# Two cross-attention layers and a grouped one: another order of loads and splits in the opening, other engines for queries 4 to 7, eight matmuls on zeros

### What does this kernel compute?

```python
def _cross_attention(q_in, kv_in, wq, bq, wk, bk, wv, bv, wo, bo, bias_k, bias_v):   # H=16 heads of K=128
    qh = (q_in @ wq + bq).reshape(b, q_len, H, K)
    kh = (kv_in @ wk + bk).reshape(b, t, H, K)        # t = 256 context rows, D = 256 features
    vh = (kv_in @ wv + bv).reshape(b, t, H, K)
    kh = jnp.concatenate([kh, jnp.broadcast_to(bias_k, (b, 1, H, K))], axis=1)
    vh = jnp.concatenate([vh, jnp.broadcast_to(bias_v, (b, 1, H, K))], axis=1)
    weights = jax.nn.softmax(jnp.einsum('bqhk,bthk->bhqt', qh, kh) / scale, axis=-1)
    ctx = jnp.einsum('bhqt,bthk->bqhk', weights, vh).reshape(b, q_len, H * K)
    return ctx @ wo + bo
...
x = x + _cross_attention(_layer_norm(x), ctx, ...)    # layer 1
x = x + _cross_attention(_layer_norm(x), ctx, ...)    # layer 2
x = x + gelu(_layer_norm(x) @ w_fc1 + b_fc1) @ w_fc2 + b_fc2
...
# then grouped attention: 32 heads of 8 over 8 key/value heads, with a mask, out projection, residual
x = layer_norm(x + grouped_attention(x, ctx, mask) @ Wo + bo)
```

### Which lines change?

The first load (context and key weights of set 0, 512 KB) becomes two, the second with the key weights of head 1; the host lays these weights out by head. `small` (x, identity, columns) goes from ScalarE's queue to third place on SyncE's. Loads of sets 1 to 3 and of the first query and output weights are cut and ordered anew; set 3 is split like sets 1 and 2 (key half by ScalarE and VectorE, value half by ScalarE and POOL). Values 0 are computed in two halves with the turning of x between. Eight matmuls on a tile of zeros stand at TensorE's start. In the grouped part, the queries of heads 4 to 7 are made by one VectorE addition and two POOL operations in place of four ScalarE activations and four VectorE operations.

```diff
-        return [G + 3]
+        return [G + 3] if G else []
-HALVED = (1, 2)
+WARM = 8
+HALVED = (1, 2, 3)
...
-            sp.dma_start(first[:, :], first_d).then_inc(first_in, 16)
+            sp.dma_start(first[:, 0:FIRST], first_d[:, 0:FIRST]).then_inc(first_in, 16)
+            sp.dma_start(first[:, FIRST:], first_d[:, FIRST:]).then_inc(first_in1, 16)
+            sp.dma_start(small[:, :], small_d).then_inc(small_in, 16)
             sp.dma_start(wkv[0][:, half:NKV], wkv_d[0][:, half:NKV]).then_inc(wv0_in, 16)
             load_wq(0)
             sp.dma_start(wkv[1][:, 0:half], wkv_d[1][:, 0:half]).then_inc(wk1_in, 16)
+            sp.dma_start(wkv[1][:, half:NKV], wkv_d[1][:, half:NKV]).then_inc(wv1_in, 16)
+            sp.dma_start(wkv[0][:, NKV:NPKV], wkv_d[0][:, NKV:NPKV]).then_inc(row0_in, 16)
             load_wq(1)
-            sp.dma_start(wkv[0][:, NKV:NPKV], wkv_d[0][:, NKV:NPKV]).then_inc(row0_in, 16)
-            sp.dma_start(wkv[1][:, half:NPKV], wkv_d[1][:, half:NPKV]).then_inc(wkv_in[1], 16)
+            sp.dma_start(wkv[1][:, NKV:NPKV], wkv_d[1][:, NKV:NPKV]).then_inc(wkv_in[1], 16)
             sp.dma_start(wkv[2][:, 0:half], wkv_d[2][:, 0:half]).then_inc(wk2_in, 16)
             sp.dma_start(wkv[2][:, half:NPKV], wkv_d[2][:, half:NPKV]).then_inc(wkv_in[2], 16)
+            sp.dma_start(wkv[0][:, 0:half], wkv_d[3][:, 0:half]).then_inc(wk3_in, 16)
             load_wq(2)
-            load_wkv(3)
-            for G in range(RAW_QO):
+            load_wo(0)
+            sp.wait_ge(v_done, 1)
+            sp.wait_ge(vrow_ready, 1)
+            sp.dma_start(wkv[0][:, half:NPKV], wkv_d[3][:, half:NPKV]).then_inc(wkv_in[0], 16)
+            for G in range(1, RAW_QO):
                 load_wo(G)
... POOL
+            pool.memset(zeros[:, :].bitcast(F32), 0.0).then_inc(zeroed, 1)
+                if J == 1:
+                    pool.wait_ge(row0_in, 16)
+                    value_row(0)
                 value_row(J)
-            pool.wait_ge(row0_in, 16)
-            value_row(0)
+            pool.wait_ge(rest_sum, 1)
+            pool.tensor_copy(QT[:, 4:KVH, :], q_rest).then_inc(rest_hi, 1)
+            pool.wait_ge(rest_hi, 1)
+            lower = slice(P // 2, P)
+            pool.tensor_tensor(QT[lower, 4:KVH, :], q_rest[lower], QT[lower, 4:KVH, :].bitcast(F32),
+                               ALU.subtract).then_inc(rest_lo, 1)
... ScalarE
-            act.dma_start(small[:, :], small_d).then_inc(small_in, 16)
-                if G < LAST:
+                if 0 < G < LAST:
                     output_weights_hi(G)
                 if G == 0:
                     value_weights_hi(2)
+                    key_weights_hi(3)
...
                 if G == 0:
                     turned_out(G)
+                    output_weights_hi(G)
+                    value_weights_hi(3)
-                if k == 0:
-                    for j in range(4, KVH):
-                        grouped_query_hi(j)
... VectorE
+            dve.wait_ge(gq_done, query_place(KVH - 1)[2])
+            dve.tensor_tensor(q_rest, Ob[:, :].rearrange("p (k q) -> p k q", k=4),
+                              over_columns(cols[:, C_GQ + 4:C_GQ + KVH], 4, Q), ALU.add).then_inc(rest_sum, 1)
             for k in range(KVH):
-                if k == 0:
-                    for j in range(4, KVH):
-                        grouped_query_lo(j)
... TensorE
-            pe.wait_ge(first_in, 16)
+            pe.wait_ge(zeroed, 1)
+            for _ in range(WARM):
+                pe.matmul(Sb[0][:, :], zeros[:, 0:P], zeros[:, :], start=True, stop=True)
             first_keys()
             pe.wait_ge(wv0_in, 16)
-            first_values()
+            first_values(0)
             turn_x(0)
+            first_values(1).then_inc(v_done, 1)
             query(0)
```

More of the change, by code:

```diff
@@ L123, in build @@
         cT = first[:, 0:KC * S].rearrange("p (k t) -> p k t", k=KC)
-        wk0 = first[:, KC * S:]
+        wk0 = first[:, KC * S:].rearrange("p (h k c) -> p h k c", h=HG, k=KC)
+        FIRST = KC * S + KC * K
         cTh, cTl = sb("cTh", [P, KC, S], F32R), sb("cTl", [P, KC, S], F32R)
@@ L149, in build @@
         minus_half = sb("minus_half", [P, 1])
+        zeros = sb("zeros", [P, 512], F32R)
         kvn, kn_hi = sb("kvn", [P, TC, KVW]), sb("kn_hi", [P, TC, KVH * HD], F32R)
@@ L168, in build @@
         values_flat = values[:, :, :, :].rearrange("p j t c -> p (j t c)")
+        q_rest = values_flat[:, 0:4 * Q].rearrange("p (k q) -> p k q", k=4)
         gPT = [values_flat[:, (i + 1) * NPT:(i + 2) * NPT].rearrange("p (t c) -> p t c", t=TC) for i in range(2)]
@@ L187, in build @@
         PTb_flat = PTb[:, :, :, :].rearrange("p a b q -> p (a b q)")
-        small_in, first_in, rows_in = sem("small_in"), sem("first_in"), sem("rows_in")
+        zeroed = sem("zeroed")
+        small_in, first_in, first_in1, rows_in = sem("small_in"), sem("first_in"), sem("first_in1"), sem("rows_in")
         mask_in, gmask_in = sem("mask_in"), sem("gmask_in")
@@ L195, in build @@
         wv0_in, wk1_in, wk2_in, row0_in = sem("wv0_in"), sem("wk1_in"), sem("wk2_in"), sem("row0_in")
+        wv1_in, wk3_in = sem("wv1_in"), sem("wk3_in")
         wk_hi, wk_lo = sem("wk_hi"), sem("wk_lo")
@@ L217, in build @@
         gq_done, gq_hi, gq_lo = sem("gq_done"), sem("gq_hi"), sem("gq_lo")
+        rest_sum, rest_hi, rest_lo = sem("rest_sum"), sem("rest_hi"), sem("rest_lo")
         g_scored, g_masked, g_exp, g_turned = sem("g_scored"), sem("g_masked"), sem("g_exp"), sem("g_turned")
@@ L281, in load_wkv @@
             def load_wkv(J):
[L283 to L289, removed]
+                if J - RAW_KV in HALVED:
+                    sp.wait_ge(wk_lo, J - RAW_KV)
+                sp.wait_ge(wkv_lo, J - RAW_KV)
                 sp.wait_ge(vrow_ready, J - RAW_KV + 1)
@@ L496, in key_weights_hi @@
             def key_weights_hi(J):
-                act.wait_ge((wk1_in, wk2_in)[J - 1], 16)
-                act.activation(wkvh[J][:, 0:KC * GC], wkv[J][:, 0:KC * GC], ACT.Copy).then_inc(wk_hi, 1)
+                act.wait_ge((wk1_in, wk2_in, wk3_in)[J - 1], 16)
+                act.activation(wkvh[J % SPLIT_KV][:, 0:KC * GC], wkv[J % RAW_KV][:, 0:KC * GC],
+                               ACT.Copy).then_inc(wk_hi, 1)
             def value_weights_hi(J):
-                act.wait_ge(*landed(J))
-                act.activation(wkvh[J][:, KC * GC:NKV], wkv[J][:, KC * GC:NKV], ACT.Copy).then_inc(wkv_hi, 1)
+                if J == 1:
+                    act.wait_ge(wv1_in, 16)
+                else:
+                    act.wait_ge(*landed(J))
+                act.activation(wkvh[J % SPLIT_KV][:, KC * GC:NKV], wkv[J % RAW_KV][:, KC * GC:NKV],
+                               ACT.Copy).then_inc(wkv_hi, 1)
             def weights_hi(J):
@@ L763, in key_weights_lo @@
                 dve.wait_ge(wk_hi, J)
-                dve.tensor_tensor(wkvl[J][:, 0:KC * GC], wkv[J][:, 0:KC * GC], wkvh[J][:, 0:KC * GC].bitcast(F32),
-                                  ALU.subtract).then_inc(wk_lo, 1)
+                dve.tensor_tensor(wkvl[J % SPLIT_KV][:, 0:KC * GC], wkv[J % RAW_KV][:, 0:KC * GC],
+                                  wkvh[J % SPLIT_KV][:, 0:KC * GC].bitcast(F32), ALU.subtract).then_inc(wk_lo, 1)
             key_weights_lo(1)
@@ L784, in _ @@
                         (key_lo if kind == "K" else value_out)(J)
-                if G < LAST:
+                if 0 < G < LAST:
                     output_weights_lo(G)
+                if G == 0:
+                    key_weights_lo(3)
                 for kind, J in mid:
@@ L789, in _ @@
                         (key_lo if kind == "K" else value_out)(J)
+                if G == 0:
+                    output_weights_lo(G)
                 if G == NG:
@@ L920, in first_keys, with first_values @@
             def first_keys():
-                for h in range(HG):
+                for h, landed_h in enumerate((first_in, first_in1)):
+                    pe.wait_ge(landed_h, 16)
                     for kc in range(KC):
-                        ins = pe.matmul(Kb[:, h, :], wk_at(wk0, kc, h), cT[:, kc, :], start=(kc == 0), stop=(kc == KC - 1))
+                        ins = pe.matmul(Kb[:, h, :], wk0[:, h, kc, :], cT[:, kc, :], start=(kc == 0), stop=(kc == KC - 1))
                 ins.then_inc(k_done, 1)
[L927 to L933, removed]
+            def first_values(t):
+                for kc in range(KC):
+                    ins = pe.matmul(Vb[:, t, :], cT[:, kc, t * P:(t + 1) * P], wv_at(wkv[0], kc),
+                                    start=(kc == 0), stop=(kc == KC - 1))
+                return ins
             def key_job(J):
@@ L1145, in grouped_score @@
                 pe.wait_ge(kp_ready, k + 1)
-                pe.wait_ge(gq_lo, k + 1)
+                if k < 4:
+                    pe.wait_ge(gq_lo, k + 1)
+                else:
+                    pe.wait_ge(rest_lo, 1)
                 for half in range(2):
@@ L1217, in _ @@
                 if k == 1:
```

(5 more changed lines are left out.)

### What did one profiled run look like?

The page is one execution under the profiler, slowest core; times in us unless marked ns, Lnnn a source line. Parts: engine busy times, 40 slices in busy tenths (PEclk is TensorE's granted clock), DMA queues, the critical chain, the costliest instruction groups (busy, mean ns, idle before and its releaser), DMA issues.

```text
span 170.0 us, 3541 instructions; the slowest of 8 cores (166.7 to 170.0 us)
## 1 busy us (share of the span) xinstructions
PE 147.2 (87%) x1212; PEld 134.0 (79%) x1212; DVE 111.5 (66%) x311; ACT 105.9 (62%) x292; POOL 76.7 (45%) x78
## 2 busy tenths in 40 slices
PE   0398997999999999999879999999978979599960
PEld 0277997999999988999868999899967958365730
DVE  0243879779789788475649677887622039998842
ACT  3123695865965957433573986567537827999910
POOL 0055075734724738948049279700008989200001
PEclk9999999999999999999999999999999999999995
DMA  4999977999773769600995344076000000000000
GB/s 108 261 289 271 286 269 219 298 305 329 288 223 126 278 213 261 239 0 0 264 337 193 110 123 97 30 287 272 0 0 4 0 2 0 0 2 4 4 0 31
DMA packets 8657, 25.60 MB, mean 151 GB/s; under 512 B 1088, under 2 KB 1344, under 8 KB 8384
## 3 DMA queue, kind: packets, MB, share of 16 engines
q1 hardware_dynamic: 8496, 25.11, 46.0%
q10 hardware_dynamic: 144, 0.28, 0.8%
HBM read 25.25 MB, written 0.13 MB: 149 GB/s over the span
## 4 chain that ended last, share of the span: by engine, by line
PE 53%; ACT 16%; DMA 12%; DVE 9%; issue 4%; POOL 3%; POOLq 0%; SPq 0%; ACTq 0%; DVEq 0%
ACT wqo_ring L639 7%; PE Ob L1008 5%; DMA wkv_ring<-wkv_dram 4%; PE Qb L974 4%; DMA wqo_ring<-wo_dram 4%; DMA first<-first_dram 4%; DVE prob L690 3%; PE PTb L997 3%; PE Kb L916 3%; PE Kb L917 3%; PE Kb L918 3%; PE Vb L916 3%; PE Vb L918 3%; PE Vb L917 2%; POOL wkvl L370 2%
## 5 line engine op out<-in xcount | busy, mean ns | idle before, releaser
L370 POOL TENSOR_TENSOR wkvl<-wkv_ring,wkvh 128x1024 fp32r<-128x1024 f32 (+1 forms) x15 | 34.6, 2307 | 40.7 <-ACT wkvh L510 33.4
L548 ACT ACTIVATE prob<-Sb,nmax 128x257 f32<-128x257 f32 x32 | 14.9, 472 | 12.1 <-DVE nmax L682 12.0
L494 ACT ACTIVATE keys_hi<-Kb 128x512 fp32r<-128x512 f32 x16 | 9.6, 599 | 17.8 <-PE Kb L918 14.6
L690 DVE TENSOR_SCALAR prob<-prob,rsum 128x256 f32<-128x256 f32 x32 | 19.8, 660 | 0.6
L1008 PE MATMUL Ob<-PT,values 128*128 128x128 f32 x128 | 17.3, 278 | 1.3 <-ACT PT L556 1.3
L916 PE MATMUL Kb<-cTh,wkvl 128*128 128x256 f32 x60 | 17.5, 292 | 0.9 <-POOL wkvl L370 0.9
L916 PE MATMUL Vb<-wkvh,cTl 128*128 128x256 f32 x60 | 17.9, 299 | 0.0
L974 PE MATMUL Qb<-hT,wqo_ring 128*128 128x128 f32 x128 | 16.9, 275 | 0.6 <-ACT hT L561 0.6
L1008 PEld LDWEIGHTS Ob<-PT,values 128*128 128x128 f32 x128 | 15.6, 192 | 1.9 <-ACT PT L556 1.8
L917 PE MATMUL Kb<-cTl,wkvh 128*128 128x256 f32 x60 | 16.9, 282 | 0.0
L918 PE MATMUL Kb<-cTh,wkvh 128*128 128x256 f32 x60 | 16.8, 280 | 0.0
(11 more groups left out here) (164 smaller groups left out, 423.9 us busy)
## 6 DMA issues: line engine op xcount, KB each, us to landing
wkv_ring<-wkv_dram SPq DMA_DIRECT2D x13, 768.0 KB, 6.5
wqo_ring<-wq_dram SPq DMA_DIRECT2D x16, 256.0 KB, 7.1
wqo_ring<-wo_dram SPq DMA_DIRECT2D x16, 256.0 KB, 5.5
wkv_ring<-w_dram SPq DMA_DIRECT2D x2, 1024.0 KB, 8.0
wkv_ring<-wkv_dram SPq DMA_DIRECT2D x4, 256.0 KB, 8.0
wkv_ring<-wkv_dram SPq DMA_DIRECT2D x2, 512.0 KB, 9.3
rows<-rows_dram SPq DMA_DIRECT2D x1, 832.0 KB, 9.9
gw<-gw_dram SPq DMA_DIRECT2D x1, 640.0 KB, 5.6
```

Of the source, the lines that this page charges most:

```text
L370: pool.tensor_tensor(wkvl[i][:, part], wkv[J % RAW_KV][:, part], wkvh[i][:, part].bitcast(F32), ALU.subtract).then_inc(wkv_lo, 1)
L548: act.activation(prob[:, h, :], Sb[h][:, 0:T1], ACT.Exp, bias=nmax[:, h:h + 1], accum_out=sums[:, h:h + 1]).then_inc(exp_done, 1)
L690: ins = dve.tensor_scalar(prob[:, h, 0:S], prob[:, h, 0:S], rsum[:, h:h + 1], None, ALU.mult)
```

### What were the times without the change?

| what | value |
|---|---|
| time, median of 3 (range) | 172.05 us (172.02 to 172.08) |
| the profiled execution: its own time, its span on the slowest core | 171.83 us, 170.0 us |
| spans of the 8 cores | 166.7 to 170.0 us |
| TensorE matmuls / VectorE / ScalarE / POOL busy | 147.2 / 111.5 / 105.9 / 76.7 us |
| chain that ended last, by engine | PE 53%, ACT 16%, DMA 12%, DVE 9%, issue 4%, POOL 3% |
| DMA | 25.60 MB, mean 151 GB/s |

### What was expected?

The prediction took TensorE's slow start and a chain of loads and splits to bound the opening, and ScalarE's back-to-back exponentials to fill the tail. 172.05 - 3.3 (opening) - 0.9 (tail) = 167.85 us; predicted 167.8, range 166.0 to 170.0.

### Faster or slower?

Faster: a run takes 2.8% less time than it did.

The changed kernel takes 167.03 us (median of 4 runs, 166.47 to 167.16) against 172.06 us for the kernel before: a ratio of 0.9715, 95% interval 0.9694 to 0.9735, 2.9% faster. The profiled execution took 166.99 us; its span on the slowest core is 165.2 us against 170.0.

The account below looks back on a forecast made before the run.

Parts of the forecast that it names:

- the account of the opening: Opening: bound by TensorE's slow start and a chain of loads and splits; 3.3 us counted by the keys of set 3.
- matmuls on zeros that bring TensorE to its full rate: Opening: full rate in time for the first keys and values, removing 2.0 us of keys and 1.0 us of values.
- the smaller first load could land up to 1 us earlier: Opening: first part is 384 of 512 KB; none of the gain counted, as TensorE then still waits for x.
- Halving weight set 3 takes POOL's 2.39 us out of the chain: Opening, ahead of set 3's keys: POOL's split leaves the chain; counted within the opening's 3.3 us.
- The loads must run ahead of a faster TensorE: Opening: the reason given for counting 3.3 us together by the time of the keys of set 3.
- The tail, with the queries of heads 4 to 7 moved off ScalarE: Tail: ScalarE's 1.12 us and VectorE's 1.17 us leave, VectorE gets about 0.7 us, POOL two operations; 0.9 us counted.
- The feared way to slower: ScalarE waits in order for set 3's earlier key weights, half-rate TensorE starves; about 172.8 us, slower given chance 0.05.

### Why was the prediction right, and where it was not?

The forecast was 167.8 us in a range of 166.0 to 170.0, and 167.03 was measured. The total and the two places, the opening and the grouped part, were right; the account of the opening was not.

The main cause of the 5.0 us is the opening: the keys of weight set 3, behind which TensorE works almost without a gap (35.33 of 36 us on one core), start 3.3 us earlier in the mean of the cores, and 3.0 us of it is left where the grouped part begins. The largest pieces are the order of the first loads (1.27 us at query 0) and the split of set 3 in halves (0.97 us at its keys). The tail adds 1.2 us, and 0.3 us lies after the last matmul.

- **The forecast gave the opening 3.3 us, most of it (2.0 us of keys and 1.0 of values) to matmuls on zeros that bring TensorE to its full rate.** This step failed. Without the zeros the changed kernel's query 0 starts only 0.24 us later and the kernel takes 0.9740 of the time before instead of 0.9715, intervals overlapping. The zeros added alone to the kernel before give 0.9971, an interval that holds 1. There are three reasons. The zeros left the first keys at 2.0 to 3.25 us in the changed kernel, and alone in the kernel before only one core of eight took them in 2.0 us. In the changed kernel, which starts its keys early, even keys of 3.78 us (without the zeros) end at 8.2 us, just when the value weights land. And in the kernel before the core at the full rate started query 0 at 11.87 us, but then waited 0.83 us for POOL's split of set 3, as all cores had done.
- **The forecast saw that the smaller first load could land up to 1 us earlier, and counted none of it**, because TensorE would still wait for x. It does wait for x now, but in the kernel before it was behind x: x was normalised at 9.5 us (mean of the cores) and turned at 12.2, after half-rate keys and values that had started at 6.6 us. In the changed kernel keys 0 start at 4.9 us, and x, normalised at 9.4 us, is turned at 9.4. With both first loads issued as before, keys 0 started at 6.9 us and query 0 came 1.27 us later. So the earlier keys were a way to x that did not need the full rate. What matters is the queue: with `small` (x, identity, columns) issued by ScalarE again, the first part landed at 6.6 us in the mean in place of about 4.5, and query 0 came 0.65 us later; with the load uncut nothing was lost. "DMA: Bandwidth & Descriptors" of the Trainium skill ("Queues, rings and completion order") says that each DMA engine takes turns between the queues that have work, packet by packet; the trace agrees, with 140 packets (0.39 MB) of one queue and 95 (0.20 MB) of the other by 5.0 us.
- **Halving weight set 3 takes POOL's 2.39 us out of the chain.** This held. Before, all 8 cores waited for this split ahead of the keys of set 3 (0.54 to 0.86 us); after, none does. Split whole again, its keys start 0.97 us later and all 8 cores wait.
- **The loads must run ahead of a faster TensorE.** They nearly did: 0.45 us came back as a wait for query 3's weights, which landed at 27.02 us on the core that is shown.
- **The tail, with the queries of heads 4 to 7 moved off ScalarE, was given 0.9 us.** The direction was right and the size low: 1.2 us between the traces, and 1.3 us when the old operations alone were put back. That is near the 1.12 us that the four activations took on ScalarE; how much of it is ScalarE's work and how much VectorE's, no run separates. POOL was done 0.5 us before the score that needs its result, so its two operations cost nothing.

That the sum came near is in part luck: two errors stood against each other, too much for the zeros and nothing for the order of the first loads. The feared way to slower, TensorE starving behind ScalarE's earlier key weights of set 3, did not show: no core waits ahead of these keys.

The opening's parts do not add up to the whole. At query 0 the change gains 2.1 us, of which undoing the first loads gives back 1.3, the zeros 0.2 and the turn of x nothing. The 0.6 us left are not assigned: the early keys and the full rate can stand in for one another. With both first loads as before, a core that took its keys in 1.99 us from 6.89 us started query 0 at 11.07 us, and one that took 3.65 us from 7.16 us started it at 12.59. No run undid the zeros or the turn of x together with the first loads, and none put back the order of the later loads by itself. The pieces of the opening are read from one trace of each kernel; no whole time of a kernel with one of them undone has an interval clear of the changed kernel's.

The 0.33 us after the last matmul lies in SyncE's closing instructions: from its last branch to its drain it takes 0.42 us in the kernel before and 0.17 us after, on every core. All variants of the changed kernel have the short form, that with `small` on ScalarE's queue too, so the cause stays open.

### What carries over to other kernels?

Where the first matmul waits for one load, look at what is issued beside it: here a second load on another queue, issued at the same time (0.73 and 0.74 us), took its share of the transfers, and the urgent one landed 2 us later. Put the two on one queue in the order of need, before cutting the load smaller. And before counting a slow clock as a cost, look at what the engine would wait for if it were fast: here keys that took 3.78 us in place of 2.7 us cost 0.24 us, because the weights for the next step had not landed earlier.

### What did the runs show of the hardware?

- The granted clock of the profile does not tell at which rate these matmuls ran. It reads 1.00 (its level of 2.4 GHz) where the first keys take 3.78 us after TensorE had been idle (core 5 of the kernel before) and where the same keys take 1.99 us (core 5 with the zeros in front):

```profile
7.20:10.98 3.78, 3.78 (x9) 3.06 (x10) 2.27 (x9) 0.61 (x1) 1.91 (x5) 1.00 1.02 315
...
7.33:9.32 1.99, 1.99 (x9) 1.78 (x10) 1.59 (x7) 0.61 (x1) 0.84 (x1) 1.00 1.01 321
```

  The rate is to be read from the durations. "TensorE: Matmul & The Clock Gate" of the Trainium skill ("Part 1: The HAM clock gate") gives an idle array 1.2 GHz, half of the full 2.4 GHz. The durations agree (3.78 is 1.9 times 1.99); the granted clock does not show it.
- A stretch of 3.78 us of matmuls on zeros did not settle the rate of what followed. After it, with a pause of 1.35 us, one core worked at the half rate throughout; with a pause of 2.23 us, another at the full rate throughout.
- With a 270 KB load on a second queue a 384 KB load landed about 2 us later in the mean of the cores (6.6 against 4.5 us), and the 270 KB gained nothing: they were there at 6.8 us against 6.6 us in the same queue.
